# Rounding to fp8 with the magic number taken off on VectorE, diagonals on GpSimd, two-operand operations as scalar_tensor_tensor, and a new order

## What was changed

Three parts and an order. In `prep` and in the feed-forward the power is now positive and added first; in `prep` a new VectorE pass `rounded` subtracts it from `u_q`, and the turn has one matmul per chunk, on `u_q` alone. All other VectorE `tensor_tensor` calls with both operands in SBUF become `scalar_tensor_tensor` with a multiplication by 1.0. The feed-forward's diagonals (`f_xdiag`, `f_diag`) go from ScalarE, one activation per chunk, to GpSimd, one `tensor_tensor` per group of up to four chunks; `f_largest` and `f_xlargest` become bf16. The lists of calls of all engines and of the DMA queue are put in a new order.

```diff
-ROUNDER = -24.0
+ROUNDER = 24.0
...
-        f_largest = take("f_largest", [P, KF])
+        f_largest = take("f_largest", [P, KF], BF16)
...
+        def one_pass(dve, to, a, b, op):
+            return dve.scalar_tensor_tensor(out=to, in0=a, scalar=1.0, in1=b, op0=ALU.mult, op1=op)
...
-                dve.tensor_tensor(u_largest[:, rows, :], u_abs[:, rows, :], few, ALU.max).then_inc(prep_scale, 1)
+                one_pass(dve, u_largest[:, rows, :], u_abs[:, rows, :], few, ALU.max).then_inc(prep_scale, 1)
...
             def powers(dve, u):
                 dve.wait_ge(prep_scaled, 2 * u + 2)
                 if u >= 2:
-                    dve.wait_ge(prep_T, 2 * (u - 2) + 2)
+                    dve.wait_ge(prep_round, u - 1)
...
-                dve.tensor_tensor(u_q[:, u % 2, :, :], u_x[:, u % XRING, :, :], u_power[:, u % 2, :, :],
-                                  ALU.subtract)\
+                one_pass(dve, u_q[:, u % 2, :, :], u_x[:, u % XRING, :, :], u_power[:, u % 2, :, :], ALU.add)\
                    .then_inc(prep_add, 1)
 
+            def rounded(dve, u):
+                dve.wait_ge(prep_add, u + 1)
+                dve.tensor_tensor(u_q[:, u % 2, :, :], u_q[:, u % 2, :, :], u_power[:, u % 2, :, :], ALU.subtract)\
+                   .then_inc(prep_round, 1)
+
             def turn(pe, u, half):
-                pe.wait_ge(prep_add, u + 1)
+                pe.wait_ge(prep_round, u + 1)
...
-                    to = bank[7][:, k * P:(k + 1) * P]
-                    pe.matmul(to, u_q[:, u % 2, c, :], u_diag[:, u % 2, c, :], start=True, stop=False)
-                    last = pe.matmul(to, u_power[:, u % 2, c, :], u_diag[:, u % 2, c, :], start=False, stop=True)
+                    last = pe.matmul(bank[7][:, k * P:(k + 1) * P], u_q[:, u % 2, c, :], u_diag[:, u % 2, c, :],
+                                     start=True, stop=True)
...
-                dve.tensor_tensor(a_bias[:, part], a_max[:, part], minus_scale[:, :], ALU.mult).then_inc(attn_soft, 1)
+                one_pass(dve, a_bias[:, part], a_max[:, part], minus_scale[:, :], ALU.mult).then_inc(attn_soft, 1)
...
-                dve.tensor_tensor(a_p[:, n % 2, :, :], a_p[:, n % 2, :, :], spread(a_inv[:, part]), ALU.mult)\
+                one_pass(dve, a_p[:, n % 2, :, :], a_p[:, n % 2, :, :], spread(a_inv[:, part]), ALU.mult)\
...
-            def diagonal(act, t, g):
-                n = t * NG + g
-                act.wait_ge(ffn_d, n * FD + 2)
-                if t:
-                    act.wait_ge(ffn_dT, n - NG + 1)
-                for c in range(*GROUPS[g]):
-                    last = act.activation(f_diag[:, c, :], ident16[:, :], ACT.Copy, scale=f_largest[:, c:c + 1])
-                last.then_inc(ffn_diag, 1)
...
+        class ffn_pool:
+            def diagonal_x(pool, t):
+                pool.wait_ge(ffn_x, t * FX + 2)
+                if t:
+                    pool.wait_ge(ffn_xT, t)
+                pool.tensor_tensor(f_xdiag[:, :, :], ident16[:, :].unsqueeze(1).broadcast_to([P, KD, P]),
+                                   spread(f_xlargest[:, :]), ALU.mult).then_inc(ffn_xdiag, 1)
+
+            def diagonal(pool, t, g):
+                n = t * NG + g
+                a, b = GROUPS[g]
+                pool.wait_ge(ffn_d, n * FD + 2)
+                if t:
+                    pool.wait_ge(ffn_dT, n - NG + 1)
+                pool.tensor_tensor(f_diag[:, a:b, :], ident16[:, :].unsqueeze(1).broadcast_to([P, b - a, P]),
+                                   spread(f_largest[:, a:b]), ALU.mult).then_inc(ffn_diag, 1)
...
             prep.diagonal(pool, 13, 0)
+            ffn_pool.diagonal(pool, 0, 2)
+            inverse_deviation(pool, "ffn", 1)
+            ffn_pool.diagonal(pool, 0, 3)
             prep.diagonal(pool, 13, 1)
-            inverse_deviation(pool, "ffn", 1)
+            ffn_pool.diagonal_x(pool, 1)
+            ffn_pool.diagonal(pool, 1, 0)
```

More of the change, by code:

```diff
@@ L285, in normalise @@
                .then_inc(norm[phase], 1)
-        prep_abs, prep_scale, prep_diag, prep_scaled, prep_power, prep_add, prep_T, prep_T_sb = (
-            sem(f"prep_{n}") for n in ("abs", "scale", "diag", "scaled", "power", "add", "T", "T_sb"))
+        prep_abs, prep_scale, prep_diag, prep_scaled, prep_power, prep_add, prep_round, prep_T, prep_T_sb = (
+            sem(f"prep_{n}") for n in ("abs", "scale", "diag", "scaled", "power", "add", "round", "T", "T_sb"))
         class prep:
@@ L307, in scales @@
                 few = to_fp8[:, 0:units * CHUNKS].rearrange("p (u c) -> p u c", c=CHUNKS)
-                dve.tensor_tensor(u_inv[:, rows, :], u_inv[:, rows, :], few, ALU.mult).then_inc(prep_scale, 1)
+                one_pass(dve, u_inv[:, rows, :], u_inv[:, rows, :], few, ALU.mult).then_inc(prep_scale, 1)
             def diagonal(pool, u, half):
@@ L508, in top_weigh @@
                 dve.wait_ge(mix_top, t * MIXTOP + 20)
-                dve.tensor_tensor(by_row(weight), by_row(weight), inverse.unsqueeze(2).broadcast_to([P, 8, SEQ]),
-                                  ALU.mult).then_inc(mix_top, 1)
+                one_pass(dve, by_row(weight), by_row(weight), inverse.unsqueeze(2).broadcast_to([P, 8, SEQ]), ALU.mult).then_inc(mix_top, 1)
             def wide_products(dve, t, part):
@@ L1024, in scales_x @@
                 done(1)
-                dve.tensor_tensor(f_xlargest[:, :], f_xabs[:, :], guard[:, 0:KD], ALU.max).then_inc(ffn_x, 1)
+                one_pass(dve, f_xlargest[:, :], f_xabs[:, :], guard[:, 0:KD], ALU.max).then_inc(ffn_x, 1)
                 done(2)
@@ L1064, in hidden @@
                 done(1)
-                dve.tensor_tensor(f_largest[:, a:b], f_abs[:, a:b], guard[:, 0:b - a], ALU.max).then_inc(ffn_d, 1)
+                one_pass(dve, f_largest[:, a:b], f_abs[:, a:b], guard[:, 0:b - a], ALU.max).then_inc(ffn_d, 1)
                 done(2)
@@ L1068, in hidden @@
                 done(3)
-                dve.tensor_tensor(f_inv[:, a:b], f_inv[:, a:b], to_fp8[:, 0:b - a], ALU.mult).then_inc(ffn_d, 1)
+                one_pass(dve, f_inv[:, a:b], f_inv[:, a:b], to_fp8[:, 0:b - a], ALU.mult).then_inc(ffn_d, 1)
             def rounded(dve, t, g):
@@ L1085, in rounded @@
                 done(2)
[L1086 removed]
+                one_pass(dve, f_q[:, a:b, :], f_s[:, a:b, :], mine, ALU.add).then_inc(ffn_r, 1)
                 done(3)
[L1088 removed]
+                dve.tensor_tensor(f_q[:, a:b, :], f_q[:, a:b, :], mine, ALU.subtract).then_inc(ffn_r, 1)
             def update(dve, t):
@@ L1277, in _ @@
             moe_pe.times_a(pe, 1, (2, 3))
-            moe_pe.score(pe, 1)
-            prep.turn(pe, 1, 0)
             moe_pe.times_b(pe, 0)
             moe_pe.turn_z(pe, 1)
+            prep.turn(pe, 1, 0)
+            moe_pe.times_b(pe, 1)
             prep.turn(pe, 1, 1)
-            moe_pe.times_b(pe, 1)
+            attn_pe.values_context(pe, 1)
+            attn_pe.turn_x(pe, 0)
             prep.turn(pe, 2, 0)
-            attn_pe.turn_x(pe, 0)
+            attn_pe.queries(pe, 0, 0, 0)
             prep.turn(pe, 2, 1)
-            attn_pe.queries(pe, 0, 0, 0)
             attn_pe.queries(pe, 0, 0, 1)
@@ L1290, in _ @@
             attn_pe.keys_rows(pe, 0)
+            prep.turn(pe, 3, 0)
             attn_pe.queries(pe, 0, 1, 0)
-            prep.turn(pe, 3, 0)
             attn_pe.queries(pe, 0, 1, 1)
+            attn_pe.queries(pe, 0, 1, 2)
             attn_pe.score(pe, 0, 0)
-            attn_pe.queries(pe, 0, 1, 2)
-            attn_pe.queries(pe, 0, 2, 0)
             prep.turn(pe, 3, 1)
             attn_pe.values_rows(pe, 0)
-            attn_pe.queries(pe, 0, 2, 1)
+            attn_pe.queries(pe, 0, 2, 0)
@@ L1310, in _ @@
-            attn_pe.values_context(pe, 1)
             attn_pe.attend(pe, 0, 0)
             attn_pe.score(pe, 0, 2)
-            prep.turn(pe, 5, 1)
-            attn_pe.turn_p(pe, 0, 1)
             attn_pe.queries(pe, 1, 0, 0)
             attn_pe.queries(pe, 1, 0, 1)
+            attn_pe.output(pe, 0, 0, 0)
+            prep.turn(pe, 5, 1)
+            attn_pe.output(pe, 0, 0, 1)
+            attn_pe.queries(pe, 1, 0, 2)
+            prep.turn(pe, 6, 0)
+            attn_pe.turn_p(pe, 0, 1)
@@ L1317, in _ @@
+            attn_pe.queries(pe, 1, 1, 0)
             attn_pe.keys_rows(pe, 1)
-            prep.turn(pe, 6, 0)
+            prep.turn(pe, 6, 1)
+            attn_pe.queries(pe, 1, 1, 1)
+            attn_pe.attend(pe, 0, 1)
+            prep.turn(pe, 7, 0)
             attn_pe.score(pe, 0, 3)
-            attn_pe.queries(pe, 1, 0, 2)
-            attn_pe.queries(pe, 1, 1, 0)
             attn_pe.turn_p(pe, 0, 2)
-            prep.turn(pe, 6, 1)
-            attn_pe.attend(pe, 0, 1)
-            attn_pe.queries(pe, 1, 1, 1)
@@ L1326, in _ @@
-            attn_pe.output(pe, 0, 0, 0)
-            prep.turn(pe, 7, 0)
-            attn_pe.output(pe, 0, 0, 1)
+            attn_pe.queries(pe, 1, 1, 2)
             attn_pe.output(pe, 0, 0, 2)
+            attn_pe.output(pe, 0, 1, 0)
```

(181 more changed lines are left out.)

272 lines of the change are left out of this document (120 added, 152 removed).

## The computation

```python
x = x + tanh(g_xattn[0]) * autocorrelation(layernorm(x), ctx, ctx)   # fft, top 8 lags
x = x + tanh(g_ffn[0]) * low_rank_experts(layernorm(x), A, B, Wq, keys)
x = x + tanh(g_xattn[1]) * cross_attention(layernorm(x), ctx, Wq, Wk, Wv, Wo)
x = x + tanh(g_ffn[1]) * ffn(layernorm(x), W0, bias0, W1, bias1)

def _quant_dequant_fp8(x):          # per row, per chunk of 128
    scale = maximum(max(abs(chunk)), 0.0001) / 448
    return (chunk / scale).astype(float8_e4m3fn).astype(float32) * scale
def ffn(X):
    D = gelu(qdq(X) @ qdq(W0).T + bias0)      # 512 -> 1792
    return qdq(D) @ qdq(W1).T + bias1         # 1792 -> 512
```

## Where the time went without the edit

| | before |
|---|---|
| time, median of 2 runs | 188.4 us (188.13 to 188.67) |
| the profiled execution: its time, its span on the slowest core | 188.63 us, 186.9 us |
| spans of the 8 cores | 180.4 to 186.9 us |
| TensorE matmul busy | 166.6 us (89%), 1002 matmuls |
| VectorE busy | 142.3 us (76%), 323 instructions |
| ScalarE busy | 137.0 us (73%), 414 instructions |
| GpSimd busy | 40.1 us (21%), 55 instructions |
| chain of waits by engine | PE 74%, DVE 10%, ACT 5%, issue 3%, DMA 3% |

### Profiler output for the unedited kernel

One profiled execution on the slowest core, in us unless ns is written; L12 is line 12 of the kernel. 1 busy time (PEld: TensorE's weight loads), 2 busy tenths in 40 slices (PEclk: granted clock), 3 DMA queues, 4 the chain that ended last, 5 costly groups with the idle time before them and its releaser, 6 DMA issues.

```text
span 186.9 us, 3124 instructions; the slowest of 8 cores (180.4 to 186.9 us)
## 1 busy us (share of the span) xinstructions
PE 166.6 (89%) x1002; PEld 114.7 (61%) x1002; DVE 142.3 (76%) x323; ACT 137.0 (73%) x414; POOL 40.1 (21%) x55
## 2 busy tenths in 40 slices
PE   0889999989999899999999999999999995389871
PEld 0428485454665499798899686668756443266450
DVE  2445799989879899949897778587997958868751
ACT  2046657312464869999999999999999799958961
POOL 1120000083100973325204422132222003000000
PEclk9999999999999999999999999999999999579978
DMA  4499999305320012102894021000000000000002
GB/s 124 107 308 313 343 335 312 130 0 152 128 59 4 7 49 61 56 10 61 295 354 125 7 56 56 0 5 0 0 0 5 0 0 0 0 0 5 0 36 76
DMA packets 7636, 16.72 MB, mean 90 GB/s; under 512 B 818, under 2 KB 1203, under 8 KB 7620
## 3 DMA queue, kind: packets, MB, share of 16 engines
q1 hardware_dynamic: 7620, 16.53, 27.9%
HBM read 16.00 MB, written 0.52 MB: 88 GB/s over the span
## 4 chain that ended last, share of the span: by engine, by line
PE 74%; DVE 10%; ACT 5%; issue 3%; DMA 3%; SPq 2%; POOL 1%; DVEq 0%; ACTq 0%; POOLq 0%
PE bank L720 12%; PE bank L775 11%; PE bank L667 4%; PE bank L924 4%; PE bank L673 4%; PE bank L396 4%; PE bank L738 4%; PE bank L577 4%; PE bank L561 4%; PE bank L761 3%; PE bank L414 3%; DMA tab<-in_tables 3%; PE bank L355 3%; PE bank L356 3%; DVE wprod L518 2%
## 5 line engine op out<-in xcount | busy, mean ns | idle before, releaser
L317 POOL TENSOR_TENSOR u_diag<-ident,u_largest 128x512 bf16<-128x512 bf16 x28 | 31.3, 1126 | 63.2 <-PE bank L356 60.8
L325 ACT ACTIVATE u_x<-u_raw,u_inv 128x128 f32<-128x128 bf16 x112 | 35.3, 395 | 2.1 <-DVE u_inv L308 2.0
L720 PE MATMUL bank<-a_nT,wqkv 128*128 128x128 f32 x192 | 24.4, 277 | 0.2 <-ACT a_nT L800 0.2
L720 PEld LDWEIGHTS bank<-a_nT,wqkv 128*128 128x128 f32 x192 | 23.2, 192 | 2.0 <-issue 1.0
L775 PE MATMUL bank<-wo,a_o 128*128 128x512 f32 x48 | 23.7, 603 | 0.0
L364 ACT CAST w<-bank 128x512 fp32r<-128x512 f32 x28 | 16.4, 585 | 5.3 <-PE bank L356 5.1
L293 DVE TENSOR_REDUCE u_abs<-u_raw 128x8 bf16<-128x1024 bf16 x14 | 16.8, 1208 | 2.5 <-DMA u_raw<-in_W 2.5
L355 PE MATMUL bank<-u_diag,u_q 128*128 128x128 bf16 x112 | 15.9, 223 | 2.0 <-ACT w L364 2.0
L343 DVE TENSOR_TENSOR u_q<-u_x,u_power 128x1024 bf16<-128x1024 f32 x14 | 17.0, 1217 | 0.1
L356 PE MATMUL bank<-u_diag,u_power 128*128 128x128 bf16 x112 | 15.9, 222 | 0.0
L263 POOL TENSOR_TENSOR rstd<-mv,eps_power 128x1 f32<-128x1 f32 x8 | 3.5, 442 | 52.8 <-DVE mv L258 52.8
(11 more groups left out here) (149 smaller groups left out, 342.0 us busy)
## 6 DMA issues: line engine op xcount, KB each, us to landing
u_raw<-in_W SPq DMA_DIRECT2D x14, 256.0 KB, 2.7
wqkv<-in_Wqkv SPq DMA_DIRECT2D x1, 3072.0 KB, 18.9
wo<-in_Wo SPq DMA_DIRECT2D x1, 3072.0 KB, 13.7
wqkv<-in_Wqkv SPq DMA_DIRECT2D x1, 1536.0 KB, 12.3
low_a<-in_A SPq DMA_DIRECT2D x1, 1024.0 KB, 9.2
low_b<-in_B SPq DMA_DIRECT2D x1, 1024.0 KB, 5.3
a_ctx<-in_ctxT SPq DMA_DIRECT2D x1, 768.0 KB, 13.9
xs<-in_x SPq DMA_DIRECT2D x2, 256.0 KB, 4.5
```

What stands on the lines that cost most here:

```text
L317: pool.tensor_tensor(u_diag[:, u % 2, part, :], ident16[:, :].unsqueeze(1).broadcast_to([P, KD, P]), spread(u_largest[:, u, part]), ALU.mu ...
L325: last = act.activation(u_x[:, u % XRING, c, :], u_raw[:, u % RING, c, :], ACT.Copy, scale=u_inv[:, u, c:c + 1])
L720: last = pe.matmul(bank[n % 2][:, m * P:(m + 1) * P], wqkv[:, c, at:at + P], a_nT[:, c, :], start=(c == 0), stop=(c == KD - 1))
```

## On the chip

New time over old: 1.0138, so slower.

| | before | after |
|---|---|---|
| time, median | 187.47 us (10 runs, 185.49 to 189.69) | 189.62 us (11 runs, 188.78 to 190.50) |
| ratio to before | | 1.0138 (95% interval 1.0096 to 1.0179) |
| the profiled execution: its time, its span | 188.63 us, 186.9 us | 188.78 us, 187.0 us |
| spans of the 8 cores | 180.4 to 186.9 us | 184.9 to 187.0 us |
| matmuls, TensorE busy | 1002, 166.6 us | 890, 161.0 us |

A forecast was written before the change was run, and what follows sets the result against it. TensorE was taken to bound the stretch from 60 to 150 us, with ScalarE nearly as full. The terms summed as 188.4 - 5 (middle) - 2 (tail), rounded to 182 us, with a range of 176 to 188.5.

The forecast's parts named there:

- What bounds the middle: From 60 to 150 us TensorE sets the pace, ScalarE nearly as full; with hand-overs 85 us expected, a gain of 5 us.
- TensorE's saving: Weight turns drop the second matmul of each pair: 112 x 0.11 = 12 us of TensorE time, 8 us between 60 and 150 us.
- VectorE's extra pass: 14 added subtractions of 128x1024 at 0.7 us each, 10 us in all, 6 to 7 us between 60 and 150 us.
- ScalarE's relief in the tail: In the tail ScalarE's diagonals, 28 of 391 ns, leave for GpSimd, nearly idle there: a gain of 2 us.
- The head at zero: The new order of the head counted as 0, since VectorE is full there and gets more.
- `scalar_tensor_tensor` at zero: Using it in place of `tensor_tensor` should cost about the same per element, counted as 0.
- The named counter-case: VectorE and ScalarE come late for TensorE, GpSimd's in-order queue holds the last normalisation, the 12 us turn into waits: 191 us.

## Review

### Why the prediction was wrong

182 us (176 to 188.5) and faster was forecast; it is 189.62 us and slower. The main cause lies behind 150 us, in the tail. TensorE ran there at about half its clock (granted clock 0.52 from 160 to 170 us on core 6, 0.84 before), which cost 2.9 us: matmuls with unused results, sized to TensorE's gaps in the tail of the changed kernel, brought its 189.62 us back to 186.74, as fast as before (ratio 0.9980, 0.9937 to 1.0024). Then, the diagonals that left ScalarE for GpSimd hold up VectorE: moved alone, with all else as before, they took 188.76 and 189.19 us in the two of four runs that had no late core, against 187.04. The forecast had no term for the first and booked the second as a gain of 2 us. As a third part, the new order ends the head 2.6 us later.

What lowered the clock was not separated fully, but it was not VectorE's hold-up alone. On core 6 from 150 to 160 us TensorE had 46 matmuls before and 21 after the change. With the single-matmul turns alone, the diagonals still on ScalarE, it had 27, and 13 of 48 cores had a mean clock below 0.95; with the diagonals alone on GpSimd it had 34, and none of 32 cores had. So the turns' part of the change, the saving itself, took part in it.

**What bounds the middle: right, but the gain is not the turns' alone.** From 60 to 150 us TensorE was said to be the limit, with ScalarE close behind. TensorE is still busy for 88.67 of 90 us, and the attention's stage became 3.9 us shorter, near the forecast 5 us. The single-matmul turns alone shortened it by 1.9 us (90.6 to 88.7), the diagonals alone lengthened it by 1.2. All operations of the change in the order of before left it at 91.6 us, and only the new order brought it to 86.7. That the sum comes near the forecast is in part luck.

**TensorE's saving: mis-sized by a factor of two.** The 112 removed matmuls were priced at 0.11 us each, 12 us. That spacing was read at 162 us, where TensorE was at half clock (0.50). At full clock eight matmuls of a turn took 0.45 us (43.21 to 43.66 us on core 6), 0.055 each: 112 x 0.055 = 6 us in all, some 4 us in the middle. With the single-matmul turns alone core 6's span went from 182.0 to 179.5 us.

**VectorE's extra pass: too cheap.** 14 subtractions at 0.7 us were expected, 10 us; they took 882 ns each, 12.3 us. The bare price is 0.69 us, as at least half of them in the kernel with the turns alone show (median 692 ns, longest 1411 to 1415); that the rest is waiting inside the instruction is read from subtractions such as the one of 1.41 us that runs beside a GpSimd diagonal at 88.3 us. VectorE was expected near 80 us in the middle and has 83.41; it still did not become the fullest engine there.

**ScalarE's relief in the tail: wrong sign.** Moving its diagonals to a nearly idle GpSimd was to give 2 us; alone, it cost some 1.9. This is the step that failed worst. GpSimd's 1.04 us diagonal holds VectorE's operations that start beside it: a four-element multiplication went from 161 to 770 ns on average. Starting the diagonals two small operations later moved the hold-up to `f_xpower` (1.16 us) and left the time at 189.82 us. The price could be read before the change: there `a_bias`, also four elements, took 0.90 us beside one of the diagonals that GpSimd writes for the weights. Such a diagonal, and none of the moved ones, also holds the last normalisation `f_n` in the changed kernel, 1.25 us for 0.54; with the moved diagonals back on ScalarE it took 1.26 us or more on 12 of 16 cores.

**The clock: left out.** No term of the sum had it, though the page of before showed a granted clock of 0.5 and 0.7 in the slices from 159 to 168 us. The stretch from the eviction of the second tile's transposed feed-forward input, `f_xT`, to the end was 23.0 us before, 26.7 after, and 23.8 with TensorE kept busy by the added matmuls. So 2.9 of the 26.7 us are the clock. With the turns alone the same stretch took 22.2 us on a core whose clock came back and 27.4 us on one where it stayed at half until 170 us, and the slower one counts.

**The head at zero: wrong.** The experts ended 3.2 us later on core 6. 0.6 us of that came with the operations in the old order (60.5 against 59.9), 2.6 us with the new order. Its chain of waits has context keys (2.68 us of matmuls) between the second tile's transposition and its scores; that these are the 2.6 us is argued from the chain, and no run put them back alone.

**`scalar_tensor_tensor` at zero: borne out by the rows.** 128x512 with an fp32 operand takes 692 ns in both forms, and both are held beside GpSimd (890 ns). It was not run alone. Not every call took the new form: the second steps of the feed-forward rounding (425 ns before and after) and three small ones stayed `tensor_tensor`.

**The named counter-case** saw VectorE late and the 12 us turned into waits, with 191 us. VectorE did come late, beside GpSimd's diagonals. GpSimd's queue did not hold the last normalisation: GpSimd computed its input from 152.02 to 152.84 us, as soon as VectorE had the variance, and VectorE was held inside the instruction. There were no 12 us to lose, but 6. That 191 us is nearer to the result than the forecast is in part luck.

**The sum.** 188.4 - 5 - 2 is 181.4 and was written as 182; that changes nothing. By core 6 the terms came out as -3.9 us for the middle, +5.3 us for the tail and +3.2 us for the head.

Open: whether the kernel before would gain from a busy TensorE as well, what lowered the clock in which share, and what the new order is worth net.

### What to carry to other kernels

Before moving work to an idle engine, look in the timeline at what else runs at that moment, and price the operations of the neighbour that it can hold; here 1.04 us of GpSimd cost VectorE up to 0.73 us each time, and the trace before the change had the price already. Take the price of a matmul from a row at full clock. Where matmuls are removed or an engine is freed in a latency-bound stretch, ask whether TensorE will idle enough there to lose its clock. With eight cores, a gain that seven show and one gives back is no gain: read the clock of every core.

### What the hardware showed that was not expected

- Whether a core's clock comes back in the tail differs between cores of one execution with the same instructions: 0.99 and 0.51 from 160 to 170 us, with spans of 179.5 and 184.8 us.
- Otherwise useless matmuls made two kernels faster: 31 of them, some 7 us at 0.22 us each, 189.62 to 186.74 us; 21 of them, some 5 us, 187.6 to 183.97 us.
- A VectorE operation on four elements with two inputs in SBUF lasts as long as the GpSimd diagonal beside it still runs (0.89 us for 0.16). A reduction of 512 elements that starts 0.09 us behind a diagonal keeps its 0.69 us.
